# Single-head attention layer: VectorE's group statistics in step 1 of eight in place of step 4

**Profile.** One profiled execution on the slowest core, in us unless ns is written; L12 is line 12 of the kernel. 1 busy time (PEld: TensorE's weight loads), 2 busy tenths in 40 slices (PEclk: granted clock), 3 DMA queues, 4 the chain that ended last, 5 costly groups with the idle time before them and its releaser, 6 DMA issues. The chain is left out here.

```text
span 2871.5 us, 68938 instructions
## 1 busy us (share of the span) xinstructions
PE 2542.3 (89%) x25182; PEld 1339.7 (47%) x25182; DVE 2031.1 (71%) x2355; ACT 1610.3 (56%) x2858; POOL 1726.7 (60%) x1148
## 2 busy tenths in 40 slices
PE   3699999999899999999999999999878888886989
PEld 1244444444444444444444444444444444442986
DVE  6787877878788787877778787788165656664344
ACT  1366666666666666666666666666725444454202
POOL 3377777777677777767777777777833333332230
PEclk8799999999999999999999999999989899998999
DMA  4011111011111111111111111111013333334432
GB/s 168 23 24 24 31 28 36 24 24 24 24 36 27 31 24 24 24 24 43 27 25 24 24 24 26 44 24 38 2 21 68 66 66 62 64 69 96 108 87 117
DMA packets 211833, 125.32 MB, mean 44 GB/s; under 512 B 149696, under 2 KB 182464, under 8 KB 211136
## 3 DMA queue, kind: packets, MB, share of 16 engines
q1 hardware_dynamic: 211520, 120.94, 17.7%
HBM read 28.33 MB, written 8.39 MB: 13 GB/s over the span
## 5 line engine op out<-in xcount | busy, mean ns | idle before, releaser
L437 POOL TENSOR_TENSOR pair_sum<-probs 128x1024 f32<-128x1024 f32 x512 | 1212.5, 2368 | 557.1 <-ACT probs L511 557.1
L511 ACT ACTIVATE probs<-ring_ps 128x512 f32<-128x512 f32 x2048 | 1112.2, 600 | 605.2 <-PE ring_ps L704 600.9
L849 DVE TENSOR_REDUCE part_max<-quad_ps 128x4 f32<-128x2048 f32 x512 | 1169.6, 2284 | 230.9 <-PE quad_ps L694 226.0
L704 PE MATMUL ring_ps<-q_stack,k_stack 97*128 97x256 f16 x4096 | 644.6, 278 | 7.7 <-ACT probs L511 5.9
L716 PE MATMUL avs_ps<-probs,v_keys 128*32 128x256 f32 x8224 | 562.2, 392 | 2.2 <-POOL pair_sum L437 2.2
L704 PEld LDWEIGHTS ring_ps<-q_stack,k_stack 97*128 97x128 f16 x4096 | 307.0, 98 | 391.6 <-issue 222.8
L1206 POOL TENSOR_TENSOR prob_part<-prob,prob_part 128x1024 f16<-128x1024 f32 x64 | 136.1, 2126 | 343.0 <-ACT prob_part L1260 343.0
L694 PE MATMUL quad_ps<-k_high,q_high 32*128 32x512 f16 x2048 | 209.3, 399 | 131.8 <-DVE part_max L849 91.6
L721 PE MATMUL avs_ps<-pair_sum,ones 128*32 128x256 f32 x4112 | 321.1, 385 | 0.0
L716 PEld LDWEIGHTS avs_ps<-probs,v_keys 128*32 128x32 f32 x8224 | 217.0, 110 | 206.1 <-issue 105.4
L1356 PE MATMUL s_ps<-hs_part,qs 128*128 128x512 f16 x768 | 191.0, 402 | 10.1 <-DVE X L1439 5.9
(11 more groups left out here) (260 smaller groups left out, 3337.9 us busy)
## 6 DMA issues: line engine op xcount, KB each, us to landing
q_stack<-q_high SPq DMA_DIRECT2D x256, 64.0 KB, 2.0
k_stack<-k_high SPq DMA_DIRECT2D x256, 64.0 KB, 2.0
style<-style_in SPq DMA_DIRECT2D x16, 1024.0 KB, 10.5
X<-x_in SPq DMA_DIRECT2D x8, 1024.0 KB, 15.6
q_stack<-q_low SPq DMA_DIRECT2D x128, 64.0 KB, 2.0
k_stack<-k_low SPq DMA_DIRECT2D x128, 64.0 KB, 2.0
out<-X SPq DMA_DIRECT2D x8, 1024.0 KB, 4.0
probs<-w_in SPq DMA_DIRECT2D x2, 1024.0 KB, 8.8
```

Of the source, the lines that this page charges most:

```text
L437: nc.gpsimd.tensor_tensor(pair_sum[step % 2][:], probs_of[:, :, 0:QUARTER], probs_of[:, :, QUARTER:2 * QUARTER], ALU.add).then_inc(add_don ...
L511: nc.scalar.activation(probs[step % 4][:, g, :], bank_of(s, step, g, is_last(u)), ACT.Exp, scale=HEAD_SCALE).then_inc(act_free, 1)
L704: last = nc.tensor.matmul(out[:, kb * QUARTER:(kb + 1) * QUARTER], k_stack[s][0:MAX_ROW + 1, g, j * P:(j + 1) * P], q_stack[s][0:MAX_ROW + ...
L849: nc.vector.reduce_max(part_max[:, :, i, half], quad_ps[:], AX.X).then_inc(quad_free, 1)
```

**Starting point.**

- median of 3 runs: 2869.83 us (2866.43 to 2870.73)
- the profiled execution: 2873.18 us
- its span: 2871.5 us
- PE (TensorE) busy: 2542.3 us, 89%
- DVE (VectorE) busy: 2031.1 us, 71%
- ACT (ScalarE) busy: 1610.3 us, 56%
- POOL (GpSimd) busy: 1726.7 us, 60%
- scores of the single-head layer: first at 2120.3 us, last at 2616.8 us

**Reference program.**

```python
def _L2_conv_ref(x, gn_w, gn_b, qw, qb, kw, kb, vw, vb, ow, ob):
    h = _group_norm(x, gn_w, gn_b)            # 32 groups of 8 channels, over 1024 positions
    hf = h.reshape(B, C, H * W)
    q = jnp.einsum('oc,bcn->bno', qw, hf) + qb
    k = jnp.einsum('oc,bcn->bno', kw, hf) + kb
    v = jnp.einsum('oc,bcn->bno', vw, hf) + vb
    w_ = jax.nn.softmax(jnp.einsum('bnc,bmc->bnm', q, k) * C ** (-0.5), axis=-1)
    o = jnp.einsum('bnm,bmc->bnc', w_, v)
    o = jnp.einsum('oc,bnc->bon', ow, o) + ob[None, :, None]
    return x + o.reshape(B, C, H, W)
```

**Change tried.** The call that makes the statistics of the batch two ahead moves from the end of step 4 to the end of step 1 of VectorE's program. In step 1 it stands behind the normalisation of the next batch's second half of channels; the work itself, its operands and all other programs stay as they are.

```diff
                         dve.wait_ge(h_split, n * CB + (i + 1))
                         apply_norm((n + 1) % B, n + 1, 1 - e, i)
-                    if i == 4 and not is_last_batch(n):
+                    if i == 1 and not is_last_batch(n):
                         channel_stats(nc, dve, gn, X, (n + 2) % B, n + 2)
                     if i == 5 and not is_last_batch(n):
                         dve.wait_ge(item_free, item_count(n, ("gn", CB - 1)) + ITEM_BANKS)
```

**Estimate beforehand.** TensorE was taken to set the layer's pace, except for its wait at step 5's group products. An output product 7.7 us earlier in seven batches gives 54 us, less 3 for small waits: 51 us, so 2819 us, range 2804 to 2838.

**Effect.** Change in run time: -1.5%.

| | before | after |
|---|---|---|
| median | 2868.13 us (4 runs, 2861.23 to 2870.73) | 2827.70 us (4 runs, 2822.38 to 2829.96) |
| the profiled execution | 2873.18 us | 2829.96 us |
| its span | 2871.5 us | 2828.2 us |
| PE busy | 2542.3 us | 2531.1 us |
| DVE busy | 2031.1 us | 2037.2 us |

The ratio after to before is 0.985, with a 95% interval of 0.9836 to 0.9863: 39 to 47 us less. The predicted 2819 us was 9 us low, and the range of 2804 to 2838 us held the time.

What follows compares the result with a forecast made beforehand.

Steps and rivals of the forecast that it cites:

- The wait at the group products: Step 5, seven batches: TensorE's waits for VectorE's statistics before the two small group products, 54.3 us, were to go.
- At most 67 us: Upper limit of the gain: group products without waiting and step 5 scores back at 2.75 us, 9.6 us a batch.
- The statistics in step 1 push the chain: Steps 2 to 4: 2.65 us of statistics ahead of step 2's row maximum delay maximum, exponential, low part, transpose about 2.1 us.
- the output product starts 7.7 us earlier: Batch shown: output product at 2227.3 us or a little later, against 2235.06; 54 us over seven batches.
- I take off 3 us for small waits of the scores for the slipped exponentials: Scores waiting for the delayed exponentials: 3 us in all taken off the 54 us gain.
- The other side: Slip exceeds its slack: TensorE waits 7.7 us at the output product, plus 2.65 us a batch; 19 us slower; slower: 0.02.

**Why the prediction was right, and where a term was missed.**

The main cause of the measured 40 us: TensorE no longer waits for the signal of VectorE's statistics at the two small group products of step 5. In VectorE's program the statistics stood behind the last low part of the queries (the remainder that the high half-precision part, made by ScalarE, leaves), and that low part waits for ScalarE, so the signal came 7.7 us after TensorE was ready; these waits were 54.3 us in seven batches and are gone. With them went 14.9 us of slower matmuls: the scores behind the wait took 4.1 to 5.3 us in all seven batches, and now take 2.76 in six and 4.33 in one. Three shorter waits took 22.0 us back. That makes 54.3 + 14.9 - 22.0 = 47.2 us, and the layer's stretch is 46.9 us shorter.

Point by point:

- The wait at the group products goes as a whole: right. It is shown by runs too, not by the order of events alone. With the statistics' work left out and only the signal still given at the end of step 4, 43.3 us of the waiting stayed and the kernel took 2854.9 us. With the work done in step 1 and once more at the end of step 4, no wait came back and the kernel took 2845.4 us, against 2871.6 before.
- At most 67 us are to be won, 9.6 us a batch, with the scores back at 2.75 us: right in size. The waiting and the slower matmuls, 54.3 and 14.9 us, give 69.2.
- The statistics in step 1 push the chain of maximum, exponential, low part and transpose back by about 2.1 us: right. In one batch of each it was 6.99 us from the scores of step 5 to the last low part of the queries before, and 8.97 after, 2.0 us more; the last transpose that the output product needs was issued 3.54 us behind these scores before, and 5.52 after.
- So the output product starts 7.7 us earlier in a batch, 54 us in seven: right. Over the seven batches the way from the scores of step 5 to the output product went from 16.5 to 8.8 us in the mean, 7.7 us less. It now waits 1.68 us for the transposes in most batches; with no statistics work in step 1 it waited 0.83 us in most, so about half of that wait is the slip. With the statistics moved into VectorE's idle time of step 4 the waits at the output product and behind the exponentials were gone, for 1 us of waiting at the group products, and the kernel took 2812.3 us.
- "I take off 3 us for small waits of the scores for the slipped exponentials": this is the step that was mis-sized. Those waits, at the scores of step 6, grew by 6.3 us, but they end ahead of the output product and are covered by its term, so nothing was to be taken off for them. What was not counted lies behind it: the first scores of the next batch wait until VectorE has added the last output product to X, and that wait grew from 5.9 to 11.8 us. The gain at the output product was read as a gain to the end of the batch. With 5.9 us taken off in place of 3, the 54 us become 48, and the stretch is 46.9 us shorter.
- Why that wait grew: before, VectorE waited for the output product and added it at once (0.86 us to the scores). Now TensorE is nearly 8 us earlier, and VectorE is still in the chain of the row maximum of step 7 when the product is done. The wait was 11.6 us with no statistics work at all and 11.5 us with the work in step 4's gap, so it isn't the place of the statistics that makes it; with 2.5 us more work behind step 4 it grew to 22.3 us. It belongs to VectorE's chain from step 5 on, and to one stall in it above all: in all seven batches the negated maximum of step 7, the last instruction ahead of the addition, took 1.42 to 1.80 us, as against 0.16 in 27 of its 64 places in the layer, and the addition began 0.6 to 1.2 us behind the end of the product. By an estimate from these numbers VectorE would have been free in time without the stall. The kernel before had the stall too (1.4 to 1.8 us), but there VectorE still waited for the product behind it. Where, with the statistics in step 4's idle time, VectorE was free in time in two batches, the wait was 0.86 and 0.79 us, as before the change. No run took the stall out, so its share is not shown.
- The other side (the slip leaves its slack, 2888 us) didn't come: the new waits are 22.0 us in all, 3.1 us a batch, and not 7.7 plus 2.65.

The timelines behind the first scores' wait. VectorE in the changed kernel at the end of a batch (start, us, engine, line):

```profile
2231.68 1.22 DVE L1518 TENSOR_REDUCE s_row_max<-s_ps 128x1 f32<-128x1024 f32 x1
2232.93 0.21 DVE L1524 TENSOR_SCALAR true_max<-s_row_max,row_term 128x1 f32<-128x1 f32 x1
2233.18 1.80 DVE L1527 SCALAR_TENSOR_TENSOR s_neg_max<-row_term,true_max 128x1 f32<-128x1 f32 x1
2234.91 0.68 DVE L1439 SCALAR_TENSOR_TENSOR X<-item_ps,X 128x512 f32 x1
```

TensorE's last output matmul and the scores behind it:

```profile
2233.38 0.38 PE L1324 MATMUL item_ps<-probT,vs 128*128 128x512 f16 x1
2235.72 4.01 PE L1356 MATMUL s_ps<-hs_part,qs 128*128 128x512 f16 x12 [1.96 <-DVE X L1439]
```

The addition starts 1.15 us after the product's end (2233.76), as soon as VectorE is free, and without any idle time in its own row. In the kernel before, the same addition waited for the product:

```profile
2312.71 0.69 DVE L1439 SCALAR_TENSOR_TENSOR X<-item_ps,X 128x512 f32 x1 [1.46 <-PE item_ps L1324]
```

The layer won 46.9 us and the span of the profiled execution 43.3: the fourth layer took 3.4 us more in it, with a lower granted clock in one stretch (0.89 against 0.99). In four other executions the same part took 216.9 to 218.6 us, against 220.2 here and 216.8 before. The medians differ by 40.4 us, as the profiled execution before lay 5.1 us above its median and the one after 2.3 us.

**What to carry to other kernels.**

When a busy engine waits for a short result of another, look at what stands ahead of that result in the other engine's program, and move the result, not its length: here 2.65 us of work had a wait of 7.7 us behind it, and leaving the work out took away only 1.6 of the 7.7. Of the places tried, the best was one where that engine sat idle anyway: it was 8.6 us better than the place without idle time, where the chain behind it slips. And follow the gain to the next place where the two engines meet: what is won in the middle of a batch counts only if the follower can keep up to its end.

**What the runs showed of the hardware.**

A very small VectorE instruction can take as long as a GpSimd instruction that runs beside it. In the changed kernel, VectorE:

```profile
2197.89 2.47 DVE L55 BATCH_NORM_STATS2 s_gstat<-X 128x6 f32 x4
2200.39 0.54 DVE L59 TENSOR_TENSOR s_gstat<-s_gstat 128x8 f32<-128x8 f32 x1
...
2207.36 1.90 DVE L1527 SCALAR_TENSOR_TENSOR s_neg_max<-row_term,true_max 128x1 f32<-128x1 f32 x1
```

and GpSimd:

```profile
2198.77 2.13 POOL L1206 TENSOR_TENSOR prob_part<-prob,prob_part 128x1024 f16<-128x1024 f32 x1 [3.98 <-ACT prob_part L1260]
...
2207.12 2.13 POOL L1206 TENSOR_TENSOR prob_part<-prob,prob_part 128x1024 f16<-128x1024 f32 x1 [4.13 <-ACT prob_part L1260]
```

The negated maximum, one number in a partition, takes 0.16 us at its shortest and 1.90 us here; it ends at 2209.26, GpSimd's instruction at 2209.25. Of its 64 places in the changed kernel's layer, 27 took 0.16 us, and each of the other 37 (0.65 to 1.91 us) ended within 0.03 us of the end of a GpSimd instruction. The small product of the statistics takes 0.17 us elsewhere and 0.54 here, and both end at 2200.9. The four statistics instructions, with one input each, keep their 2.47 us although GpSimd starts in the midst of them. By the Trainium skill (SBUF — State Buffer, "SBUF: two separate sides") VectorE and GpSimd share a pair of ports under an exclusive lock, which a VectorE instruction with two SBUF inputs needs too against a GpSimd instruction that reads SBUF, and the loser waits for the whole instruction. The trace agrees in all three: the negated maximum and the small product have two inputs. A stall of 1.3 to 1.6 us stands in step 7 of seven batches too, right ahead of the addition that the first scores wait for.

TensorE's clock followed the idle time only in part. Around one wait for the statistics (2221.4 to 2229.1 us) the windows of the kernel before, 10 us each (same columns as the stretches: stretch, length, busy us of PE, PEld, DVE, ACT and POOL, granted clock, DMA share, GB/s), have granted clocks of 0.72 and 0.77, so TensorE ran a part of them at the lower of its two levels, 1.2 in place of 2.4 GHz:

```profile
2210.00:2220.00 10.00, 10.00 (x48) 4.55 (x47) 7.12 (x12) 6.38 (x9) 2.12 (x1) 1.00 0.29 55
2220.00:2230.00 10.00, 2.30 (x13) 1.34 (x12) 5.32 (x10) 4.41 (x6) 4.25 (x2) 0.72 0.55 105
2230.00:2240.00 10.00, 10.00 (x52) 4.33 (x53) 3.05 (x13) 4.61 (x6) 2.13 (x1) 0.77 0.28 54
```

Behind the waits of 7.3 to 8.5 us twelve score matmuls took 4.1 to 5.3 us. In the changed kernel, behind waits of 0.70 to 1.96 us, they took 2.76 us, but for 4.33 us in one place (behind 1.81) and 4.01 us in another (behind 1.96). With the statistics' work done twice, the first scores took 4.3 to 4.5 us in four of seven batches and 2.76 in three, all behind waits of 2.9 to 3.4 us. The Trainium skill (TensorE: Matmul & The Clock Gate, "HAM oscillation — how this bites in real kernels") describes matmuls that start at the lower clock behind waits for data. The rows behind the long waits agree; behind the short ones some do and some don't.

A cast of 128x128 elements on VectorE at the start of the layer took 11.41 us in the profiled executions of four kernels (before, after, the work done twice, the work in the gap), 4.30 us in the kernel before without the statistics work, and 0.84 us in the changed kernel without it, none of them edited there. The first scores started at 2110.4 us in the last, 8.9 us earlier than in the changed kernel. Its runs fall into two groups, 2802.4 and 2804.1 against 2814.0 and 2814.7 us. What makes the instruction long is open; it is why the experiments are compared by the stretch of the loop.
